# Scores and A times V as products of 64 partitions in two banks, K regrouped onto all partitions, engine orders changed

**Profiler page.** The page is one execution under the profiler, slowest core; times in us unless marked ns, Lnnn a source line. Parts: engine busy times, 40 slices in busy tenths (PEclk is TensorE's granted clock), DMA queues, the critical chain, the costliest instruction groups (busy, mean ns, idle before and its releaser), DMA issues. The chain is left out here.

```text
span 177.1 us, 5053 instructions; the slowest of 8 cores (173.8 to 177.1 us)
## 1 busy us (share of the span) xinstructions
PE 156.6 (88%) x2082; PEld 127.4 (72%) x2082; DVE 116.4 (66%) x211; ACT 91.1 (51%) x161; POOL 91.3 (52%) x104
## 2 busy tenths in 40 slices
PE   7999769999999996799994789996489998999693
PEld 5888658986888874778773477775267776888692
DVE  1000198992289697995925899977999997417252
ACT  3113836927636947868536628548346579003210
POOL 8268092000004329898298906998807761794000
PEclk9999996999999999999999999999999999999999
DMA  4899993022316974077974089751903650326444
GB/s 130 232 329 327 307 312 117 4 65 61 118 60 181 161 194 106 19 236 154 246 232 89 17 243 226 193 131 36 273 20 107 170 146 0 76 59 189 161 171 177
DMA packets 16486, 26.92 MB, mean 152 GB/s; under 512 B 2608, under 2 KB 6960, under 8 KB 16464
## 3 DMA queue, kind: packets, MB, share of 16 engines
q1 hardware_dynamic: 15504, 25.03, 50.1%
q0 software_dynamic: 960, 1.57, 3.7%
HBM read 10.87 MB, written 7.34 MB: 103 GB/s over the span
## 5 line engine op out<-in xcount | busy, mean ns | idle before, releaser
L427 PE MATMUL ps_p<-split,wo 128*128 128x512 f32 (+1 forms) x168 | 37.6, 372 | 7.1 <-DVE split L722 5.5
L915 POOL TENSOR_TENSOR weights<-ex,inv 128x512 f32<-128x512 f32 x16 | 16.8, 1059 | 42.2 <-DVE inv L801 27.8
L427 PEld LDWEIGHTS ps_p<-split,wo 128*128 128x128 f32 x168 | 27.3, 188 | 15.5 <-issue 6.5
L427 PE MATMUL ps_p<-split,wk 128*128 128x512 f32 x144 | 36.1, 401 | 0.0
L427 PEld LDWEIGHTS ps_p<-split,wk 128*128 128x128 f32 x144 | 26.3, 188 | 7.1 <-ACT ks L587 1.0
L617 ACT ACTIVATE pt<-weights 32x512 f32<-32x512 f32 x32 | 20.2, 631 | 12.8 <-DVE weights L810 12.5
L722 DVE SCALAR_TENSOR_TENSOR split<-oc,style,split 128x512 fp32r<-128x512 f32 (+1 forms) x20 | 16.2, 873 | 10.9 <-ACT split L536 10.9
L606 ACT ACTIVATE ex<-ex 128x512 f32<-128x512 f32 x16 | 10.1, 633 | 22.6 <-DVE ex L784 22.6
L440 PE MATMUL ps_s<-kd,kt 128*32 128x128 f32 x512 | 15.6, 274 | 6.2 <-DMA kd<-kt 6.2
L440 PEld LDWEIGHTS ps_s<-kd,kt 128*32 128x32 f32 x512 | 13.5, 110 | 9.4 <-DMA kd<-kt 7.6
L536 ACT ACTIVATE split<-oc,style 128x512 fp32r<-128x512 f32 (+1 forms) x20 | 11.1, 628 | 14.4 <-DMA oc<-ot 14.3
(11 more groups left out here) (84 smaller groups left out, 230.0 us busy)
## 6 DMA issues: line engine op xcount, KB each, us to landing
kd<-kt SPq DMA_DIRECT2D x32, 128.0 KB, 2.5
out<-xs SPq DMA_DIRECT2D x16, 256.0 KB, 2.5
xs<-in_x SPq DMA_DIRECT2D x3, 1024.0 KB, 16.6
k_scratch<-ks SPq DMA_DIRECT2D x6, 512.0 KB, 3.9
kt_in<-k_scratch SPq DMA_DIRECT2D x12, 256.0 KB, 6.1
oc<-ot SPq DMA_DIRECT2D x30, 64.0 KB, 2.4
oc<-ot POOLq DMA_DIRECT2D x18, 64.0 KB, 2.5
ks<-in_k_w_t SPq DMA_DIRECT2D x4, 256.0 KB, 7.0
```

Source lines behind the costliest of these rows:

```text
L427: last = nc.tensor.matmul(bank, w[:, a, i, P * c:P * c + P], moving, start=(i == 0 and a == d), stop=(i == C - 1 and a == 1))
L915: nc.gpsimd.tensor_tensor(prob[:, r, :].rearrange("p (n j) -> p n j", j=H), ex[:, r, :].rearrange("p (n j) -> p n j", j=H), inv[:, r, :].u ...
```

**Timings so far.**

- time, median of 3 runs: 179.78 us (179.24 to 180.28)
- the profiled execution: 178.95 us, span 177.1 us (core 4, the slowest)
- spans of the 8 cores: 173.8 to 177.1 us, granted clock 0.971 to 0.990
- PE, PEld busy: 156.6 us (88%), 127.4 us (72%)
- DVE, ACT, POOL busy: 116.4 us (66%), 91.1 us (51%), 91.3 us (52%)
- DMA: 26.92 MB, mean 152 GB/s

**Task.**

```python
def modulated_linear(x, s, aff_w, aff_b, w, b):
    style = s @ aff_w.T + aff_b
    w_mod = w[None, :, :] * style[:, None, :]
    demod = jax.lax.rsqrt(jnp.sum(w_mod * w_mod, axis=2) + EPS)
    w_mod = w_mod * demod[:, :, None]
    return jnp.einsum('bni,boi->bno', x, w_mod) + b
...
B, N, F = x.shape          # (32, 512, 512), cond_512 is (32, 256)
H = HEAD_NUM               # 16
D = F // H                 # 32
kx = modulated_linear(x, s, k_aff_w, k_aff_b, k_w, k_b)
kx = kx.reshape(B, N, H, D)
q = k = v = kx
scores = jnp.einsum('bnhd,bnjd->bnhj', q, k) / math.sqrt(D)
A = jax.nn.softmax(scores, axis=-1)
out = jnp.einsum('bnhj,bnjd->bnhd', A, v).reshape(B, N, F)
out = modulated_linear(out, s, o_aff_w, o_aff_b, o_w, o_b)
...
x = x + out
```

**Change tried.**

- A score product is made of two, each over 64 partitions (two of the four groups) and 64 columns, that write to the two banks of `ps_s`; A times V is divided in the same way over the banks of `ps_a`. The steps of the softmax, which each took one quarter with all four groups (a bank of `ps_s`), now each take one bank again, which holds two groups of both quarters. A round of 32 products of 128 columns becomes one of 64 products of 64 columns, twice (scores and A times V). Counts of the semaphores go by rounds.
- K comes back from DRAM with one DMA per block of 32 rows, which writes all 128 partitions, instead of one per group that writes 32; its stores go as three chunks and one instead of two and two.
- GpSimd regroups heads (`heads_together`) at the end of rounds and earlier or later than before (`HEADS`), and adds the output's bias for item 0 alone; ScalarE adds it for items 1 to 3.
- VectorE makes the low parts of an output's split one round later, between the shift of the first quarter and the maxima of the second. In rounds 4 and 6 A times V stands ahead of the first projection.
- GpSimd issues 8 instead of 6 of the 16 DMAs that regroup an output; for the last item SyncE, ScalarE and GpSimd share them as 6, 5 and 5, and the stores of item 1 go behind both halves. Five warm-up products instead of nine stand ahead of the first keys.

```diff
...
+HEADS = {0: [4, 5, 6, 7], 2: [8, 9], 3: [10, 11], 4: [12, 13], 5: [14, 15]}
+BIASES = {4: 1, 6: 2}
+AV_FIRST = (4, 6)
...
         weights = sb("weights", [P, 2, 2, 512])
-        pt = sb("pt", [P, 2, G, OCT, P])
+        pt = sb("pt", [P, 2, 2 * OCT * G // 2, P])
...
         REGROUP = [(hh, g) for g in range(G) for hh in range(HC)]
-        OF_POOL = [hg for n, hg in enumerate(REGROUP) if n in (3, 6, 9, 11, 13, 15)]
+        OF_POOL = [hg for n, hg in enumerate(REGROUP) if n % 2]
         OF_SP = [hg for hg in REGROUP if hg not in OF_POOL]
+        LAST_OF_SP, LAST_OF_ACT, LAST_OF_POOL = REGROUP[0::3], REGROUP[1::3], REGROUP[2::3]
+        K_STORES = [slice(0, C - 1), slice(C - 1, C)]
...
         def k_store(eng, b, n):
-            blocks = slice(2 * n, 2 * n + 2)
+            blocks = K_STORES[n]
...
-        def kt_load(eng, b, g):
-            src = k_scratch[b].rearrange("(hh d) g c t -> d hh g (c t)", d=D)
-            dst = kt_in[32 * g:32 * g + 32, :, :].rearrange("p (hh c) t -> p hh (c t)", c=C)
-            return eng.dma_start(dst, src[:, :, g, :])
+        def kt_load(eng, b, hh):
+            src = k_scratch[b][D * hh:D * hh + D, :, :, :].rearrange("d g c t -> g d (c t)")
+            return eng.dma_start(kt_in[:, C * hh:C * hh + C, :].rearrange("p c t -> p (c t)"), src)
...
                     sp.wait_ge(s["kt_ready"], Q * (b - 1))
-                for g in range(G):
-                    kt_load(sp, b, g).then_inc(kt_landed[b], DMA)
+                for hh in range(HC):
+                    kt_load(sp, b, hh).then_inc(kt_landed[b], DMA)
...
                 else:
-                    sp.wait_ge(s["s_ps"], 2 * r)
+                    sp.wait_ge(s["s_ps"], r)
...
             regroup_k(1)
+            diagonal(2)
             keep_k(2, 0)
-            diagonal(2)
...
             regroup_out(0)
+            diagonal(4)
             keep_k(3, 0)
-            diagonal(4)
...
             regroup_last(0)
+            regroup_last(1)
...
                 store(1, c)
-            regroup_last(1)
...
-            def scores(q):
-                k = q % Q
-                pe.wait_ge(s["kd_landed"], (q // 2 + 1) * G * DMA)
-                if q >= 2:
-                    pe.wait_ge(s["shifted"], q - 1)
-                for u in range(OCT):
-                    for pair in range(4):
-                        tok = QT * k + 8 * u + 2 * pair
-                        last = nc.tensor.matmul(
-                            ps_s[32 * pair:32 * pair + 32, q % 2, P * u:P * u + P],
-                            kt[:, tok:tok + 2, :].rearrange("p t h -> p (t h)"),
-                            kd[:, :, PAIRS * (q % 2) + 4 * u + pair, :], start=True, stop=True)
+            def scores(r):
+                pe.wait_ge(s["kd_landed"], (r + 1) * G * DMA)
+                if r > 0:
+                    pe.wait_ge(s["shifted"], 2 * r)
+                for q in (2 * r, 2 * r + 1):
+                    for u in range(OCT):
+                        for pair in range(4):
+                            tok = QT * (q % Q) + 8 * u + 2 * pair
+                            column = 64 * (OCT * (q % 2) + u)
+                            for half in range(2):
+                                rows = slice(64 * half, 64 * half + 64)
+                                last = nc.tensor.matmul(
+                                    ps_s[32 * pair:32 * pair + 32, half, column:column + 64],
+                                    kt[rows, tok:tok + 2, :].rearrange("p t h -> p (t h)"),
+                                    kd[rows, 2 * half:2 * half + 2, PAIRS * (q % 2) + 4 * u + pair, :],
+                                    start=True, stop=True)
...
-            def attention(q):
-                k = q % Q
-                pe.wait_ge(s["vs_ready"], q + 1)
-                pe.wait_ge(s["pt_act"], q + 1)
-                pe.wait_ge(s["pt_dve"], q + 1)
-                pe.wait_ge(s["pt_pool"], q + 1)
-                if q >= 2:
-                    pe.wait_ge(s["ot_ready"], q - 1)
-                elif q == 0:
+            def attention(r):
+                pe.wait_ge(s["vs_ready"], 2 * r + 2)
+                pe.wait_ge(s["pt_act"], 2 * r + 2)
+                pe.wait_ge(s["pt_dve"], 2 * r + 2)
+                pe.wait_ge(s["pt_pool"], 2 * r + 2)
+                if r > 0:
+                    pe.wait_ge(s["ot_ready"], 2 * r)
+                elif r == 0:
                     pe.wait_ge(s["factors_o"], 3)
-                for u in range(OCT):
-                    for g in range(G):
-                        last = nc.tensor.matmul(ps_a[32 * g:32 * g + 32, q % 2, P * u:P * u + P],
-                                                vs[:, OCT * k + u, 32 * g:32 * g + 32], pt[:, q % 2, g, u, :],
-                                                start=True, stop=True)
+                for q in (2 * r, 2 * r + 1):
+                    for u in range(OCT):
+                        n = OCT * (q % 2) + u
+                        for g in range(G):
+                            for half in range(2):
+                                rows = slice(64 * half, 64 * half + 64)
+                                last = nc.tensor.matmul(
+                                    ps_a[32 * g:32 * g + 32, half, 64 * n:64 * n + 64],
+                                    vs[rows, OCT * (q % Q) + u, 32 * g:32 * g + 32],
+                                    pt[rows, g // 2, 2 * n + g % 2, 64 * half:64 * half + 64],
+                                    start=True, stop=True)
...
             style_k(ps_v[:, 0, :], 0)
-            warm_up(ps_s[:, 1, :], 9)
+            warm_up(ps_s[:, 1, :], 5)
...
             for r in range(ROUNDS):
-                scores(2 * r)
-                scores(2 * r + 1)
+                scores(r)
...
                 values(2 * r + 1)
+                if r in AV_FIRST:
+                    attention(r - 1)
                 projection(FILLS[r][0])
-                if r > 0:
-                    attention(2 * r - 2)
-                    attention(2 * r - 1)
+                if r > 0 and r not in AV_FIRST:
+                    attention(r - 1)
...
-            attention(NQ - 2)
-            attention(NQ - 1)
+            attention(ROUNDS - 1)
...
                 last.then_inc(s["kt_act"], 1)
+            def regroup_last(half):
+                act.wait_ge(s["ot_ready"], NQ - 2 + 2 * half)
+                if half == 0:
+                    act.wait_ge(s["split_lo"], C * (2 * B - 2))
+                for hh, g in LAST_OF_ACT:
+                    oc_last_dma(act, half, hh, g).then_inc(oc_act[half], DMA)
...
+            def add_bias(b, c):
+                rows = xs[:, b, c, :]
+                act.wait_ge(s["split_lo"], C * b)
+                nc.scalar.activation(rows, rows, ACT.Identity,
+                                     bias=consts[:, BIAS_O + c:BIAS_O + c + 1]).then_inc(s["x_biased"], 1)
...
                 if q >= 2:
-                    act.wait_ge(s["av_ps"], q - 1)
+                    act.wait_ge(s["av_ps"], q // 2)
...
                     last = nc.scalar.activation(
-                        pt[rows, q % 2, :, :, 32 * pair:32 * pair + 32].rearrange("p g u f -> p u g f"),
-                        turned[rows, q % 2, :].rearrange("p (u g f) -> p u g f", u=OCT, g=G), ACT.Copy)
+                        pt[rows, q % 2, :, 32 * pair:32 * pair + 32],
+                        turned[rows, q % 2, :].rearrange("p (n f) -> p n f", f=32), ACT.Copy)
...
             def values_out(q):
...
                 if q >= Q:
-                    act.wait_ge(s["av_ps"], q - Q + 1)
+                    act.wait_ge(s["av_ps"], q // 2 - 1)
...
-            def attention_out(q):
-                b, k = divmod(q, Q)
-                act.wait_ge(s["av_ps"], q + 1)
+            def attention_out(r, half):
+                b, k = divmod(2 * r, Q)
+                act.wait_ge(s["av_ps"], r + 1)
...
                 if b < B - 1:
-                    dst = ot[:, b % 2, :, QT * k:QT * k + QT]
+                    dst = ot[:, b % 2, :, QT * k:QT * k + 2 * QT]
                 else:
-                    dst = ot_last[:, k // 2, :, QT * (k % 2):QT * (k % 2) + QT]
-                nc.scalar.activation(dst,
-                                     ps_a[:, q % 2, :].rearrange("p (t h) -> p h t", h=H),
+                    dst = ot_last[:, k // 2, :, :]
+                nc.scalar.activation(dst.rearrange("p h (n e t) -> p e n t h", e=2, t=4)[:, half, :, :, :],
+                                     ps_a[:, half, :].rearrange("p (n t h) -> p n t h", t=4, h=H),
...
                 if r > 0:
-                    attention_out(q0 - 2)
-                    attention_out(q1 - 2)
+                    attention_out(r - 1, 0)
+                    attention_out(r - 1, 1)
+                if FILLS[r][1] < FIRST_O:
+                    project_out(FILLS[r][1])
+                if r in BIASES:
+                    for c in range(2):
+                        add_bias(BIASES[r], c)
...
                 spread(q1)
```

(88 more changed lines are left out.)

**Outcome.** Change in run time: +4.8%.

The changed kernel takes 188.77 us (187.6 to 189.1) against 179.51 us before, a ratio of 1.0483 (95% interval 1.0429 to 1.0537): 9.3 us slower.

The account below looks back on a forecast made before the run. In the rounds TensorE and VectorE run close together, VectorE limiting once products shorten; TensorE's projections bound the end. 179.8 - 9 - 1 - 1.5 = 168, put at 170 us for new waits, range 163 to 182.

Parts of the forecast that it names:

- the sum: Whole kernel: 179.8 us less 9 for the rounds, 1 and 1.5 for the ends, 168 us, put at 170 for new waits.
- K's regrouping: Attention rounds: with the bias on ScalarE, it no longer stands before the normalisation; no size of its own.
- The shorter products: Scores and A times V: halves side by side, step from 1.95 to about 1.0 us, 15 us of TensorE in all.
- The strongest counter-case: Products: half loads pass singly at 26 ns, step 3.4 us, 23 us in all, about 187 us; slower by over 0.5%: 0.16.
- The reordered rounds: Eight attention rounds: bias on ScalarE, splits in the exponentials' gap, with shorter products needed: 8 to 10 us less.
- The contention term: VectorE's splits: 5.06 us beside GpSimd's bias, 2.74 without; bias on ScalarE saves about 2.3 us in each of two rounds.
- The tail and the start: Kernel ends: regrouping over three queues removes TensorE's 1.57 us wait; four fewer warm-up products save 1 to 1.5 us.
- the forecast 1 us: Start: four of nine warm-up products go, of which 1 to 1.5 us is on the path.

**Why the prediction was wrong.**

**The main cause was not in the sum.** The new K load, one DMA per block of 32 rows onto all 128 partitions, had no term in it: its cost was put at nothing without a reason. It is the whole loss. With the old loads put back alone the changed kernel goes from 188.77 us to 176.4 us, 12.4 us; with the new loads alone the kernel before goes from 179.4 us to 198.1 us. The page before gave 6.1 us for such a load and 6.2 us of TensorE's waiting at the end of the chain that it starts, so a slower load had to show there. Of K's regrouping the forecast said only that it would no longer stand before the normalisation, and that failed too, as told below.

**Why that load is slow.** The new source walks 4 groups, then 32 rows, then 2 KB. In the load the 16 DMA engines are at a share of 0.2 and 100 GB/s, against up to 0.9 and over 200 GB/s before, so GpSimd's copy starts 14.5 us after the first load instead of 9.2. With the scratch laid out so that the source is 128 rows, and the destination untouched, it starts after 7.0 us and the kernel takes 176.81 us. So it is not the 128 partitions. That layout also makes the source contiguous, but the old loads read scattered pieces of 2 KB at a share of up to 0.9, and each load by rows has 12 small packets fewer than a load by group (144 over 12 loads), where a further store adds 16: it is the 4 rows of the outermost dimension, which leave the load to 4 engines. The Trainium skill states the rule (DMA: Bandwidth & Descriptors, on why a DMA increments its semaphore by 16): the number of engines is the largest up to 16 that divides the slowest dimension of both sides. By that rule 4 engines of 16 carry this load, a share of 0.25; the trace's 0.2, a digit that holds for 0.20 to 0.30, agrees.

**How it reached the end.** The load feeds GpSimd's regrouping of heads, which feeds the block-diagonal copy, which the scores of a new item need. TensorE's wait there grew from 6.2 to 20.4 us. GpSimd runs its instructions in the order of the program, so its normalisation stood behind the late copy too (it began at 131.57 us, behind a copy that had waited until 125.62 us). After the first of these waits the granted clock fell to 0.52 for 75 to 85 us, where the kernel before had 1.00.

**The shorter products: half as forecast, and paid back.** The forecast had a stage fall from 1.95 to about 1.0 us, or rise to 3.4 us if weight loads passed singly. It fell to 1.48 us, so 16 stages give 7.5 us, not 15. Against that stand stops of TensorE within runs of products, where nothing in the program waits: with the K load repaired 4.6 to 9.8 us by core, 9.0 us of it in four stops of the slowest. With the old products put back as well the stops were gone on all cores and the time was the same (ratios 0.9797 and 0.9843 with overlapping intervals).

The likely cause of the stops is that TensorE ran out of instructions. The blocks of 16 KB on the instruction queue grew from 16 to 24 as TensorE's matmul and weight-load records grew from 4164 to 6196, some 260 records a block in both kernels. A block began to load 2.4 to 3.6 us before the end of each of the six stops of that core, and 2.4 us before the end of each of five in the kernel with the K scratch laid out anew, where one stood behind the same 61 of 128 records. No run delayed such a load by itself, so this is argued and not shown. The Trainium skill (Runtime: NRT & Kernel Launch, instruction fetch mechanics) has instructions refilled in 16 KiB blocks of 256, mostly hidden; the block size agrees with the trace (0.39 MB in 24), and if the stops are the cost of a block, it is not hidden here.

The copies of A times V also went from 1.09 to 1.95 us a round on ScalarE, and no run tested what that costs.

**The strongest counter-case had the right time for the wrong reason.** It gave 187 us, beside the measured 188.77, from weight loads passing one after the other at 26 ns. They take 1.32 us for 128, some 10 ns each. The products were not what made the kernel slower, so the match is luck.

**The reordered rounds: 8 to 10 us forecast with the products, about a quarter of it came.** With load and products as before and only the new orders, bias, splits and tail left, the kernel is 2% faster (0.9797 of 178.9 us, 3.6 us less). The contention term was right: a split's low part takes 651 ns in place of 873, since GpSimd no longer adds the bias at that time. What failed is the step from VectorE's busy time to the length of the rounds. A busy VectorE is not a wait for it: in the rounds of the kernel before, TensorE waited 4.0 us for VectorE on the slowest core, 3.0 us in the median of the cores, so 8 to 10 us were never there to gain from VectorE. With the new orders 0.9 us of the 3.0 us is left, but TensorE's wait for the block-diagonal K has grown from 4.6 to 6.6 us (medians of the cores again): what VectorE gave back is spent in front of K's chain. The first seven rounds became 2.5 us shorter even so (84.0 to 81.5 us); where that came from is open.

**The tail and the start: the right sign, less than forecast.** The wait of 1.57 us between the projections of the last item's halves is gone, as forecast, but one of 0.74 us stands ahead of the first half instead. From the last scores to the end of the span went 41.8 us before and 40.7 us with the new orders and old products (medians of the cores 41.1 and 40.5). The first scores begin 49.20 instead of 50.22 us after the start on the slowest cores; the medians of the cores are 49.6 and 50.6 us in two kernels with the old start and 48.5 to 49.7 us in four with the new one, so the forecast 1 us fits, with a scatter as large as itself.

**What to carry to other kernels.**

When a DMA is rewritten, write down the outermost dimension of both sides: onto all 128 partitions is no gain if the other side walks 4 rows outermost, and a layout of the scratch that makes it one dimension of 128 repairs it. When products are cut into more and shorter ones, count TensorE's instructions as well as its columns, and look for idle time inside runs of products. And follow a wait that looks small upstream: here 6.2 us behind a DMA chain were spent at the start of three rounds, and a load in it that took 5 us longer cost more than all the other parts gained. A busy engine is not yet a bound: add up what the others wait for it before a shorter operation on it is given a price.

**What was not expected of the hardware.**

- A load of 1 MB in four DMAs took 9 us at a share of 0.2 while almost nothing else ran; four DMAs in flight with 4 outer rows each did not spread over more engines.
- The count of small packets on the page seems to tell how many engines carried a DMA: 16 for a further store, 12 fewer for each load with 4 outer rows. This is read from totals of four kernels.
- Products of 64 partitions and 64 columns in two banks run at 1.48 us for 64 (1.95 us for 32 of twice the size), a factor of 0.76 and not 0.5.
- TensorE stops, most likely for want of instructions: four stops of 1.87 to 2.50 us in a kernel whose stages use 128 matmul records in 1.48 us, none in the same kernel with stages that use 64 in 1.95 us.
